# GpSimd's bias add, tile by tile behind the router, and two weight splits moved to VectorE, in a four-layer float32 kernel

## The edit

The bias add on GpSimd takes one tile at a time instead of two, and alternates with `cond_lo` of the next group's tile. In layer 1 it also waits until the router of the same tile has written `hs` (`hs_done`). The two weight pieces that are split during layer 1 (one in each of the last two groups) have their low part computed by VectorE, behind `turned_lo` of the group's first tile, instead of by GpSimd at the end of the step; ScalarE's high part of them moves from the end of its step to the first tile.

```diff
         def add_out(dve, G, tt):
-            dve.wait_ge(xb_done, GROUPS * min(G.L, 2) + G.g + 1)
+            dve.wait_ge(xb_done, GT * (GROUPS * min(G.L, 2) + G.g) + tt + 1)
...
-        def add_bias(pool, G):
+        def add_bias(pool, G, tt):
             if G.L == 0:
                 pool.wait_ge(x_in[G.j], 16 * (G.i + 1))
             else:
-                pool.wait_ge(xs_copy, G.tiles - 2 * GROUPS + GT)
-            rows = x[:, bass.ds(G.rows(0), GT), :]
-            pool.tensor_tensor(rows, rows, bias[:, G.L % 3, :].unsqueeze(1).to_broadcast([P, GT, D]), ALU.add)\
-                .then_inc(xb_done, 1)
+                pool.wait_ge(xs_copy, G.tiles - 2 * GROUPS + tt + 1)
+            if G.L == 1:
+                pool.wait_ge(hs_done, GT * G.g + tt + 1)
+            row = x[:, G.rows(tt), :]
+            pool.tensor_tensor(row, row, bias[:, G.L % 3, :], ALU.add).then_inc(xb_done, 1)
...
                     if L == 1:
-                        sp.wait_ge(xb_done, 2 * GROUPS)
+                        sp.wait_ge(xb_done, 2 * GT * GROUPS)
...
                     for tt in range(GT):
                         copy_x(act, n2, tt, n1)
+                        if tt == 0:
+                            for p in pieces_of(G):
+                                split_hi(act, *p)
                         act.wait_ge(ht_mm, GT * G.g + tt + 1)
                         act.activation(hth[:, tt, :], ps[6 + tt][:, 0:P], ACT.Copy).then_inc(ht_hi, 1)
                         cond_hi(act, n1, tt)
-                    for p in pieces_of(G):
-                        split_hi(act, *p)
...
                         router(dve, G, tt, link)
                         cond_sum(dve, G.later(1), tt)
                         turned_lo(dve, G, tt)
+                        if tt == 0:
+                            for k, par, _, piece in pieces_of(G):
+                                split_lo(dve, k, par, piece)
                         add_out(dve, G, tt)
...
             def _(pool):
                 def step(G):
-                    add_bias(pool, G)
-                    ahead_pool(pool, G)
-                    if G.L == 1:
-                        for n, par, _, piece in pieces_of(G):
-                            split_lo(pool, n, par, piece)
+                    n1 = G.later(1)
+                    for tt in range(GT):
+                        add_bias(pool, G, tt)
+                        if n1:
+                            cond_lo(pool, n1, tt)
```

## What the kernel has to compute

```python
def _L1_ffn_ref(x, W_base, b_base, W_router, b_router, lora_A, lora_B):
    base_out = jnp.einsum('bsd,od->bso', x, W_base) + b_base
    logits = jnp.einsum('bsd,ed->bse', x, W_router) + b_router
    weights = sparsemax(logits)                  # over 8 experts
    h = jnp.einsum('bsd,edr->bser', x, lora_A)
    expert_out = jnp.einsum('bser,bse,ero->bso', h, weights, lora_B)
    return base_out + expert_out

x = x + _L0_ffn_ref(_L0_cond_ref(x, ...), ...)
x = x + _L1_ffn_ref(_L1_cond_ref(x, ...), ...)
x = x + _L2_ffn_ref(_L2_cond_ref(x, ...), ...)   # three experts, gated
x = x + _L3_ffn_ref(_L3_cond_ref(x, ...), ...)
```

## Where the time went without the edit

| | us |
|---|---|
| median of 3 runs | 572.6 |
| lowest to highest run | 570.57 to 573.4 |
| span of the profiled execution | 569.2 |
| TensorE (PE) busy in that span | 552.8 (97%) |
| VectorE (DVE) busy | 283.4 (50%) |
| GpSimd (POOL) busy | 220.2 (39%) |
| ScalarE (ACT) busy | 199.2 (35%) |

### One profiled run, no edit

One profiled execution on the slowest core, in us unless ns is written; L12 is line 12 of the kernel. 1 busy time (PEld: TensorE's weight loads), 2 busy tenths in 40 slices (PEclk: granted clock), 3 DMA queues, 4 the chain that ended last, 5 costly groups with the idle time before them and its releaser, 6 DMA issues.

```text
span 569.2 us, 10313 instructions
## 1 busy us (share of the span) xinstructions
PE 552.8 (97%) x3558; PEld 501.2 (88%) x3558; DVE 283.4 (50%) x784; ACT 199.2 (35%) x345; POOL 220.2 (39%) x152
## 2 busy tenths in 40 slices
PE   8899999999999979999999999999999999999997
PEld 8488899898999879899898898998989989988885
DVE  0754544366766777446245452462444623653332
ACT  1623223322222228235163162451732525432220
POOL 3275645633435545122143141321421313236663
PEclk9899999999999989999999999999999999999999
DMA  8676655000003122000000000000000000302322
GB/s 200 193 222 201 215 178 162 23 13 12 12 14 69 39 93 62 0 13 2 0 13 1 3 11 0 12 0 0 12 0 12 3 0 1 99 7 86 96 83 88
DMA packets 30702, 31.99 MB, mean 56 GB/s; under 512 B 9976, under 2 KB 22904, under 8 KB 30648
## 3 DMA queue, kind: packets, MB, share of 16 engines
q1 hardware_dynamic: 30192, 30.79, 18.7%
q10 hardware_dynamic: 480, 0.81, 0.4%
HBM read 26.57 MB, written 5.01 MB: 55 GB/s over the span
## 4 chain that ended last, share of the span: by engine, by line
PE 88%; DVE 4%; issue 3%; DMA 3%; POOL 1%; ACT 1%; DVEq 0%; SPq 0%; POOLq 0%
PE bank L342 24%; PE bank L358 23%; PE bank L278 15%; PE bank L249 7%; PE bank L290 7%; PE bank L256 6%; PE bank L305 2%; DMA mix_kernels<-in_kern 2%; PE bank L314 1%; DMA x_mix<-in_phases 1%; PE bank L778 1%; PE bank L324 1%; DVE sparsemax L476 1%; PE bank L298 1%; DVE sparsemax L479 1%
## 5 line engine op out<-in xcount | busy, mean ns | idle before, releaser
L559 POOL TENSOR_TENSOR cond_lo<-cond_f,cond_hi 128x512 fp32r<-128x512 f32 x64 | 83.1, 1304 | 209.1 <-ACT cond_hi L366 208.5
L342 PE MATMUL bank<-cond_lo,w_hi 128*128 128x256 f32 x384 | 109.3, 285 | 0.0
L1128 POOL TENSOR_TENSOR act_lo<-act_f,act_hi 128x512 fp32r<-128x512 f32 x48 | 62.3, 1298 | 118.1 <-ACT act_hi L398 118.1
L342 PE MATMUL bank<-cond_hi,w_hi 128*128 128x256 f32 x384 | 108.0, 281 | 0.0
L342 PE MATMUL bank<-cond_hi,w_lo 128*128 128x256 f32 x384 | 107.9, 281 | 0.0
L366 ACT ACTIVATE cond_hi<-cond_f 128x512 fp32r<-128x512 f32 x64 | 40.2, 628 | 187.5 <-DVE cond_f L416 187.2
L454 DVE SCALAR_TENSOR_TENSOR x_rows<-bank,coef,x_rows 128x512 f32<-128x512 f32 (+1 forms) x48 | 35.4, 749 | 95.3 <-PE bank L358 94.7
L342 PEld LDWEIGHTS bank<-cond_lo,w_hi 128*128 128x128 f32 x384 | 72.4, 188 | 0.4
L342 PEld LDWEIGHTS bank<-cond_hi,w_hi 128*128 128x128 f32 x384 | 72.3, 188 | 0.4
L342 PEld LDWEIGHTS bank<-cond_hi,w_lo 128*128 128x128 f32 x384 | 72.4, 188 | 0.0
L391 ACT ACTIVATE act_f<-bank,small 128x256 f32<-128x256 f32 x96 | 40.3, 470 | 69.6 <-PE bank L342 69.1
(11 more groups left out here) (162 smaller groups left out, 949.2 us busy)
## 6 DMA issues: line engine op xcount, KB each, us to landing
stage<-in_w SPq DMA_DIRECT2D x12, 512.0 KB, 4.5
x_mix<-in_phases SPq DMA_DIRECT2D x8, 512.0 KB, 4.4
rowbias<-rowbias_scratch SPq DMA_DIRECT2D x32, 128.0 KB, 3.3
x_rows<-in_x SPq DMA_DIRECT2D x8, 512.0 KB, 5.0
out<-x_rows SPq DMA_DIRECT2D x16, 256.0 KB, 2.0
stage<-in_l1row SPq DMA_DIRECT2D x6, 259.0 KB, 4.8
mix<-mix_scratch SPq DMA_DIRECT2D x96, 8.0 KB, 1.6
stage<-in_w0T SPq DMA_DIRECT2D x2, 512.0 KB, 9.8
```

The lines of the kernel that those rows point to most:

```text
L342: mm = pe.matmul(ps[SIDE[k]][:, (f % 2) * GR:(f % 2 + 1) * GR], (w1h, w1l)[a][:, e, c, f * P:(f + 1) * P], (ch, cl)[w][G.j][:, c, :], star ...
L559: pool.tensor_tensor(cl[G.j][:, :, tt * P:(tt + 1) * P], cf[:, tt, :, :], ch[G.j][:, :, tt * P:(tt + 1) * P].bitcast(F32), ALU.subtract).t ...
L1128: pool.tensor_tensor(al[buf][:, 2 * k:2 * k + 2, :], af[:, k, :, :], ah[buf][:, 2 * k:2 * k + 2, :].bitcast(F32), ALU.subtract)\
```

## Timing with the edit

The edit saved 1.7% of the run time.

The changed kernel takes 562.89 us (median of 4 runs, 562.16 to 563.79), the kernel before beside it 572.03 us (4 runs). The ratio is 0.9827 with a 95% interval of 0.9803 to 0.9851: faster by about 9.1 us in the medians. The forecast was 565.2 us with a range of 562.0 to 568.8; the direction held and the time lies near the lower end of the range.

The account below looks back on a forecast made before the run. The prediction took TensorE to bound the kernel, stopping once per group in layer 1 for the router. Waits of -7.9 us and 1.0 us charged for splits gave net -6.9 us; forecast 565.2 us, range 562.0 to 568.8.

Parts of the forecast that it names:

- The cause: Layer 1 router: L476, both operands from SBUF, takes up to 1.72 us beside GpSimd's 2.40 us bias add; TensorE waits.
- The moved add: Way to the other side: cond_sum and turned_lo held, 16 tiles losing about 1.2 us each, about 584 us; slower 0.05.
- the sum: Layer 1 waits of 7.9 us gained, 1.0 us charged for the splits: net -6.9 us, forecast 565.2 us.
- listed waits: Layer 1: seven waits of transpose L298 for hs, longest 2.9 us, should all go: -7.9 us.
- the two splits: On VectorE before add_out, 1.2 us each; can collide with cond_lo, charged 0.5 us each, 1.0 in all.
- another 0.5: End of the layer: shorter gaps may save a little more; the prediction gave no size.
- The end of the last group: Layer 1's end: shorter gaps may save a little more there, without a size.
- the collision that was feared: VectorE's splits, before add_out, can collide with cond_lo; charged 0.5 us each.
- Layers 0 and 3: Should not move, since TensorE is fed there.

## Afterwards

### Why the prediction was right in its mechanism and short in its size

**The cause was named rightly, and it is shown.** The prediction said that TensorE stopped once per group of layer 1 because one small VectorE step of the router (L476, two operands from SBUF) stood still while GpSimd's two-tile bias add of 2.4 us ran beside it. That is the main cause of the gain. With the add moved behind the router, one tile at a time, L476 took at most 0.169 us in 16 tiles, against 1.60 to 1.70 us beside the add in six groups before, and layer 1 fell from 100.2 to 90.0 us. In the last group of the kernel before two steps were held in a row, L476 for 1.72 us by GpSimd's weight split and the comparison L479 for 2.20 us by the bias add behind it, which made the longest wait, 2.93 us. With the add left in place and the router's intermediate rows kept in PSUM instead, L476's product took 0.17 us under the running add, layer 1 took 90.3 us and the kernel 562.39 us (ratio 0.9826, 0.9782 to 0.9870). Two different ways of ending the same conflict gave the same time.

The Trainium skill, SBUF — State Buffer, "Who interferes with whom", states the same as a rule: a VectorE instruction with two SBUF inputs contends with a GpSimd instruction that reads SBUF, through a pair of ports that the two share, and whoever issues first blocks the other. The traces agree in both directions: L476 took 1.60 to 1.70 us beside the add, and GpSimd's `cond_lo` was stretched from 1.29 to 1.99 and 2.07 us by a split that had started 0.3 to 0.4 us ahead of it.

**The moved add did not hold up what it runs beside now.** The prediction priced at 584 us the case that `cond_sum` and `turned_lo`, which read banks of PSUM, would be held as L476 was. They were not: over all their instructions they stayed within 0.69 and 0.29 us.

**The split of the gain.** The adds alone, with the weight splits left on GpSimd, took layer 1 to 91.7 us (8.5 less); the weight splits alone, with the add left in place, to 98.5 us (1.7 less), and the kernel to 571.76 us (ratio 0.9974, 0.9947 to 1.0000).

**The step that failed is the sum.** The prediction counted 7.9 us of listed waits as gained and charged 1.0 us for the two splits, 6.9 us net. From the 572.6 us of the kernel before that gives 565.7; the forecast of 565.2 took off another 0.5, for which no sum is given. Layer 1 gave 10.2. Three terms were off:

- *The waits were worth more than the listed idle time.* A listed wait begins at the modelled end of the last matmul. In a stream the next one would have started before that end. Before, the products ahead of the transpose L298 started at 162.10 and L298 at 164.25, 2.15 us apart; without a wait the same pair is 1.17 us apart (161.98 and 163.15). The wait was listed as 0.81 us and cost 0.98. Over all seven waits, from the transpose of the first group's first tile to that of the last group's first tile, it took 84.82 us before (116.91 to 201.73) and 75.60 in the changed kernel (119.89 to 195.49): 9.2 us, 1.3 more than the 7.9.
- *The end of the last group was left without a size.* From that last transpose to layer 2 it took 8.58 us before (201.73 to 210.31) and 7.55 in the changed kernel (195.49 to 203.04), so 1.0 us came back here. The kernel before:

```profile
201.73 0.33 PE L298 MATMUL bank<-ident,act_f 128*128 128x128 f32 x1 [2.93 <-DVE act_f L486]
...
203.30 0.51 PE L305 MATMUL bank<-l_lo,act_lo 128*128 128x256 f32 x2 [0.36 <-DVE act_lo L492]
...
204.94 3.01 PE L256 MATMUL bank<-mix,x_mix 128*128 128x128 f32 x16
```

  The changed kernel:

```profile
195.49 0.27 PE L298 MATMUL bank<-ident,act_f 128*128 128x128 f32 x1
...
196.54 0.50 PE L305 MATMUL bank<-l_lo,act_lo 128*128 128x256 f32 x2
...
197.65 1.95 PE L256 MATMUL bank<-mix,x_mix 128*128 128x128 f32 x16
```

  About half of the 1.0 us lies between L298 and L305, 1.57 us before and 1.05 after: the router had ended so late that TensorE, once resumed, waited again, 0.36 us, for `turned_lo`. The other half is the clock. It was granted at 0.88 on average from 203 to 204 and at 0.50, that is 1.2 GHz, from about 204 to 207, after the 2.93 us of idleness. The windows of that stretch of the kernel before:

```profile
204.00:205.00 1.00, 1.00 (x6) 1.00 (x6) 0.29 (x1) 0.00 (x0) 0.28 (x1) 0.50 0.98 401
205.00:206.00 1.00, 1.00 (x6) 1.00 (x6) 0.92 (x7) 0.00 (x0) 0.00 (x0) 0.50 0.30 119
206.00:207.00 1.00, 1.00 (x6) 1.00 (x6) 0.86 (x8) 0.12 (x1) 0.00 (x0) 0.50 0.00 0
```

  The column behind GpSimd's is the granted clock. From L305 to L256 it took 1.64 us before and 1.11 after. The 16 products of L256 took 3.01 us instead of 1.95, but that cost almost nothing more, as VectorE worked on the last tile's router meanwhile: from their start to the last transpose it took 2.85 us before and 2.74 after, where TensorE now waits 0.8 us for that router. In the other five kernels, whose longest wait for the router was 1.71 us or less, the clock was 1.00 all through the layer. That the long wait lowered the clock is read from this order; no run tests it by itself.
- *The two splits cost nothing, where 1.0 us was charged.* They fell in VectorE's pause before `add_out` and took 1.21 and 1.22 us; the collision that was feared came, but GpSimd's `cond_lo` was the second and carried it. That was a matter of 0.3 us: where `cond_lo` was first by 0.15 us (only the splits moved) or by 0.16 (the changed kernel without the wait for the router) the split took 2.21 us and TensorE waited 1.7 us. The prediction named the collision, but not that the order decides who pays.

7.9 + 1.3 + 1.0 is 10.2, which is what layer 1 gave. The median fell by about 9.1 us; the setup varied by 2.9 us between executions, enough to cover the rest.

**Layers 0 and 3.** They were said not to move: layer 0 took 78.6 us before and 78.8 after, layers 2 and 3 together 358.9 in both.

**What the wait for the router was good for.** Less than its place in the change suggests. Without it, with the add still cut into tiles, L476 is held by 0.4 to 0.5 us in 13 of the 16 tiles, and over the six ordinary groups TensorE loses 0.2 us by it. Layer 1 took 92.3 us without the wait and 90.0 with it, and the difference lies in the last two groups, where the splits collide with `cond_lo`. In the last but one a stretched `cond_lo` pushed the next bias add into the router, which the wait forbids, and TensorE waited 0.42 us. In the last the hold took away the router's lead over the transpose, 0.08 us instead of 0.58, so that `cond_lo` came 0.16 us ahead of the split, the split was the one held, and TensorE waited 1.71 us.

### What to carry to other kernels

When a VectorE instruction of 0.2 us shows up ten times as long and ends together with a GpSimd instruction, look at its operands: if two come from SBUF, move the GpSimd work to a stretch in which VectorE reads PSUM, cut it shorter than the slack, or keep one operand in PSUM. Price a wait of TensorE from start to start of its neighbours against the same pair without a wait, and look at the granted clock for some us behind the longest one. Where two engines can collide, the one that starts second pays, so find out which of the two has slack and let it come second.

### What was not expected of the hardware

Two operands in SBUF were not the only case of a hold. With the router's rows in PSUM, a `TENSOR_SCALAR` of 128x8 with one such tensor in SBUF (L486) took 0.52 to 0.64 us instead of 0.23 in seven of the 16 tiles and ended with the GpSimd operation beside it (the add, at 159.61, in the group shown), while a `TENSOR_SCALAR` on 128x1 (L485) and `MAX8` beside the same add kept their 0.21 and 0.17 us. The Trainium skill, SBUF — State Buffer, "Who interferes with whom", names `tensor_scalar` among the operations that can, under conditions on their operands, take the shared ports with a single SBUF input; the trace of that run agrees, at 0.52 to 0.64 us. The router had that much to spare, so it cost nothing here.
